# Latent attention of a decoder block: item scores over four PSUM banks, chunks of row maxima over three

**Profiler page.** The page is one execution under the profiler, slowest core; times in us unless marked ns, Lnnn a source line. Parts: engine busy times, 40 slices in busy tenths (PEclk is TensorE's granted clock), DMA queues, the critical chain, the costliest instruction groups (busy, mean ns, idle before and its releaser), DMA issues.

```text
span 2460.2 us, 42306 instructions
## 1 busy us (share of the span) xinstructions
PE 2316.3 (94%) x15332; PEld 1542.5 (63%) x15333; DVE 1529.4 (62%) x4508; ACT 920.1 (37%) x1960; POOL 309.4 (13%) x418
## 2 busy tenths in 40 slices
PE   6999989999999999999998999999999899969997
PEld 3555665566556565665556666665556656659997
DVE  4676467856664768846664778656664678544443
ACT  3443234643441325544441335634431246512221
POOL 2000110210100111201100111211001101131111
PEclk9999999999999999999999999989999999979999
DMA  4766200004765000005664000016762000141111
GB/s 132 147 131 115 44 1 1 2 16 90 154 144 97 18 1 1 2 15 135 145 136 85 2 1 2 2 38 148 155 123 37 1 1 2 61 163 57 53 56 34
DMA packets 245152, 156.79 MB, mean 64 GB/s; under 512 B 23995, under 2 KB 236168, under 8 KB 244584
## 3 DMA queue, kind: packets, MB, share of 16 engines
q1 hardware_dynamic: 186968, 116.16, 21.3%
q10 hardware_dynamic: 53248, 25.18, 4.9%
q0 software_dynamic: 4752, 13.02, 1.6%
HBM read 39.29 MB, written 14.32 MB: 22 GB/s over the span
## 4 chain that ended last, share of the span: by engine, by line
PE 60%; SPq 16%; DVE 10%; DMA 7%; ACT 3%; issue 2%; POOL 2%; DVEq 0%; POOLq 0%; ACTq 0%
SPq L494 16%; PE ps L1340 12%; DMA arena<-arena 7%; PE ps L1370 7%; PE ps L1436 5%; PE ps L1450 5%; PE ps L1117 4%; PE ps L1305 4%; DVE arena L1619 4%; PE ps L1057 2%; PE ps L1038 2%; PE ps L993 2%; PE ps L928 2%; PE ps L1011 2%; PE ps L944 1%
## 5 line engine op out<-in xcount | busy, mean ns | idle before, releaser
L879 ACT ACTIVATE arena<-ps 128x512 f32<-128x512 f32 (+1 forms) x640 | 320.0, 552 | 282.3 <-PE ps L1340 279.6
L1340 PE MATMUL ps<-arena 32*128 32x256 f32 (+1 forms) x2560 | 386.7, 379 | 0.0
L1340 PEld LDWEIGHTS ps<-arena 32*128 32x128 f32 x2560 | 272.7, 184 | 111.9 <-issue 72.9
L1305 PE MATMUL ps<-arena 32*128 32x512 f32 (+3 forms) x1536 | 336.5, 531 | 3.9 <-ACT arena L869 3.9
L1038 PE MATMUL ps<-arena 128*128 128x512 f32 (+3 forms) x768 | 293.8, 503 | 7.6 <-ACT arena L787 4.5
L787 ACT ACTIVATE arena<-ps,neg_max 128x128 f32<-128x128 f32 (+7 forms) x256 | 189.5, 740 | 284.3 <-DVE neg_max L1604 275.0
L1057 PE MATMUL ps<-arena 128*128 128x512 f32 (+3 forms) x768 | 266.2, 493 | 22.4 <-DMA arena<-arena 20.8
L1619 DVE STREAM_TRANSPOSE arena<-arena 128x512 f32<-128x512 f32 (+3 forms) x384 | 190.5, 548 | 109.2 <-DMA arena<-arena 108.1
L1011 PE MATMUL ps<-turned_t,arena 128*128 128x512 f32 x512 | 241.2, 597 | 1.1 <-ACT turned_t L752 1.1
L1057 PEld LDWEIGHTS ps<-arena 128*128 128x128 f32 x768 | 145.8, 192 | 152.3 <-issue 108.8
L1038 PEld LDWEIGHTS ps<-arena 128*128 128x128 f32 x768 | 138.1, 195 | 148.3 <-issue 126.2
(11 more groups left out here) (218 smaller groups left out, 3238.2 us busy)
## 6 DMA issues: line engine op xcount, KB each, us to landing
arena<-arena SPq DMA_DIRECT2D x384, 128.0 KB
arena<-arena SPq DMA_DIRECT2D x384, 64.0 KB
arena<-arena ACTq DMA_DIRECT2D x128, 128.0 KB
arena<-in_w_qkv SPq DMA_DIRECT2D x32, 384.0 KB, 4.0
arena<-arena ACTq DMA_DIRECT2D x128, 64.0 KB
arena<-in_w SPq DMA_DIRECT2D x2, 4096.0 KB, 16.6
xres_ids<-sorted_res SPq DMA_DIRECT2D x35, 129.0 KB, 2.2
xin<-sorted_rows SPq DMA_DIRECT2D x35, 128.0 KB, 2.0
```

The lines of the kernel that those rows point to most:

```text
L879: nc.scalar.activation(mprobs_t[n % BUFS][:, j, 0:QUARTER + more], ps[:, item_bank(n, j), 0:QUARTER + more], ACT.Exp).then_inc(mexp_done, 1)
L1305: last = nc.tensor.matmul(ps[:, MAX_BANK[m], at:at + n], q_heads_t[rows_j, g, t * P:(t + 1) * P], k_heads_t[rows_j, g, c * BANK:c * BANK + ...
L1340: return nc.tensor.matmul(ps[:, item_bank(n, j), kb * QUARTER:kb * QUARTER + n_q], k_heads_t[rows_j, g, keys_at:keys_at + P], q_heads_t[ro ...
```

**Starting point.**

- Time, median of 3: 2456.52 us
- Profiled execution's own time, span: 2462.3 us, 2460.2 us
- PE, DVE, ACT busy over the span: 94%, 62%, 37%
- 440 to 480 us, in the first batch's items: PE, DVE, ACT busy of 40 us: 40.00, 34.44, 24.02 us
- L1340, all batches: 2560 matmuls busy; weight loads' idle until ACT L879: 386.7 us; 25.9 us in 85 times
- L1305, all batches: 1536 matmuls busy: 336.5 us
- DVE L1818 and L1813 waiting for L1305: 69.6 and 46.8 us

**Reference program.**

```python
latent = layernorm(x @ Wdkv.T, ln_g, ln_b)
k = (latent @ Wuk.T).reshape(b, t, N_HEADS, HEAD_DIM).transpose(0, 2, 1, 3)
v = (latent @ Wuv.T).reshape(b, t, N_HEADS, HEAD_DIM).transpose(0, 2, 1, 3)
q = apply_rope(q)
k = apply_rope(k)
scores = jnp.einsum('bhqd,bhkd->bhqk', q, k) / np.sqrt(HEAD_DIM)
scores = jnp.where(causal, scores, -jnp.inf)
attn = jax.nn.softmax(scores, axis=-1)
out = jnp.einsum('bhqk,bhkd->bhqd', attn, v).transpose(0, 2, 1, 3).reshape(b, t, D_MODEL)
```

**Change tried.** The round of three banks that the items' scores use becomes a round of four (bank 6 is added), so that each head always has the same bank; the chunks' round of four banks loses bank 6. The first 12 chunk slots of a batch use seven banks in turn as before. All waits follow from these tables; the order of the instructions stays.

```diff
-CHUNK_BANKS = (0, 1, 2, 6)
+CHUNK_BANKS = (0, 1, 2)
...
-        bank = m % 7 if m < WIDE else CHUNK_BANKS[m % 4]
+        bank = m % 7 if m < WIDE else CHUNK_BANKS[m % 3]
...
-ITEM_BANKS = 3
+ITEM_BANKS = 4
```

**Effect.** Slower: a run takes 0.68% more time than it did.

The changed kernel takes 2474.2 us (median of 9 runs, 2465.42 to 2489.11) against 2456.68 us before (9 runs, 2449.13 to 2466.3). The ratio is 1.0068, with a 95% interval of 1.0048 to 1.0088: 17.5 us slower by the medians. The profiled execution took 2480.8 us, with a span of 2478.8 us.

The account below looks back on a forecast made before the run. TensorE was taken to bound the items, its time set by how long blocks behind a pair's first are held. Terms of -16 us and +21 to +27 us gave about 7 us slower: 2463 us, between 2436 and 2482 us.

Parts of the forecast that it names:

- the turns: Transposed maxima in the chunks' banks: the second chunk behind each waits 0.2 to 0.3 us longer, 12 to 18 us lost.
- narrow chunks: Item pairs that run with narrow chunks: as the hold on the exponential goes, they give back perhaps 6 us.
- pairs without chunks: Item pairs where no chunks run: some 40 held pairs in four batches give back about 0.25 us each, 10 us.
- the leading chunks: The 22 chunks that lead each batch: they end one reduction later in each batch, 3 us lost.
- The two holds: In item pairs: the second head's wait for the exponential is traded for the second chunk's wait for an earlier reduction.
- full pairs: Item pairs with full chunks: held 0.1 us longer in one pair, not in the next, so they come out even.
- VectorE's side work: Row statistics and normalisation on VectorE: less well buffered with the chunks' three banks, some 6 us lost.

**Why the direction was right and the size too small.**

**The main cause.** The change slows the kernel by 0.68% (2474.2 against 2456.68 us), because a chunk of scores now waits for VectorE's reduction of the chunk three slots earlier instead of four. The item blocks that stand behind that chunk in TensorE's queue go out only after it: in an ordinary pair the reduction ended at 478.00, the chunk went out at 478.06 and the blocks at 478.17. The chunks' round of three, put in alone, cost more than the whole change: 2489.29 us against 2455.84 us; the fourth item bank gives a part of it back. With reductions over half the columns (a full block then takes 0.42 us instead of 0.69 us), the changed kernel took 2432.23 us against 2450.07 us for the kernel before with the same reductions. So whether the change gains or loses hangs on the length of the reductions.

**How much of this was foreseen.** The forecast set 16 us given back against 21 to 27 us lost, about 7 us slower (the middle of that sum is 8 us). The direction is in part luck. With the turns at the 6 us that a run later gave them, and every other term as forecast, the sum would have been -1 us. It came out slower, and by more, because three terms missed to the other side: narrow chunks, pairs without chunks, and the leading chunks.

**The two holds, and full pairs that come out nearly even: right.** The forecast was that the second head's wait for the exponential goes, and that the second chunk of a pair then waits for the reduction of the first chunk of the pair before, 0.1 us longer in one pair and not at all in the next. The trace agrees, but for one reading: the first reduction of the pair, with its accumulator read, ended at 473.81 before the change, and not near 473.87. A full pair that took 1.33 us takes 1.40 us, and the one behind it 0.04 us less. Over 22 full pairs of a batch that stand behind no turn and near no narrow chunks, the loss is 0.5 to 0.7 us, about 0.03 us each. Idle time of the items' weight loads for the exponential fell from 25.9 to 6.7 us; that of the chunks' for the reductions rose from 15.0 to 32.1 us.

The Trainium skill, "TensorEngine Tiling (Array Packing)", section "Key Properties", says that different tiles can load weights and multiply in parallel. The trace agrees: with the shorter reductions the products of a pair's chunks and items start within 0.01 us (481.78 and 481.79) and run side by side, and the whole pair takes 1.08 us. The same list says that a change of the tiling mode drains the engine; the 0.41 us of idle load time where a pair begins behind products of another tiling fits that, but no run here isolates it.

**Pairs with narrow chunks: wrong, the largest miss.** They were to give back 6 us, for which the forecast gave no reason. In the third quarter of the queries, one chunk in three holds a block of 128 and one of 256 keys. TensorE is quick with them, but VectorE needs an operation and a read of the accumulator for each block. From the timeline after:

```profile
425.22 0.35 DVE L1818 CUSTOM_DVE_ANT_0 arena<-ps,causal_wide,arena 128x128 f32<-128x128 f32 x1 [0.29 <-PE ps L1305]
...
425.49 0.08 DVE L1818 DVE_READ_ACCUMULATOR2_ANT arena<- 128x1 f32 x1
425.49 0.48 DVE L1818 CUSTOM_DVE_ANT_0 arena<-ps,causal_wide,arena 128x256 f32<-128x256 f32 x1
...
425.81 0.18 PEld L1340 LDWEIGHTS ps<-arena 32*128 32x128 f32 x1 [0.41 <-issue]
...
426.37 0.40 PEld L1340 LDWEIGHTS ps<-arena 32*128 32x128 f32 x2
...
426.89 0.16 PEld L1370 LDWEIGHTS ps<-arena,mv_rows 128*32 128x32 f32 x8
```

The next chunk's reduction starts at 425.90, so this one of 384 columns occupied VectorE for 0.68 us, as long as a plain reduction of 512 (1.29 us for two). TensorE's pair takes 1.08 us (425.81 to 426.89), and 0.88 us before (424.71 to 425.59). The five pairs around such a place lose about 0.4 us together, three times in a batch (row statistics left aside): some 5 us lost in four batches, not 6 us gained. With the reductions over half the columns the change still made the second narrow pair 0.1 to 0.2 us longer, which fits, as VectorE's two operations for such a chunk remain. The pairs at the narrow chunks of the first quarter do give something back, but only 0.1 us at each of three places, 1 us in all.

**Pairs without chunks: mis-sized, 4 us instead of 10.** These are the tail of a batch, behind its last chunk. The forecast set a held pair of 1.13 us against an unheld one of 0.85 us. But the one of 0.85 us belongs to an item on the diagonal, whose second blocks are 128 queries wide instead of 256 (its exponentials took 0.87 us for two, and those of the other pair 1.09 us). An unheld pair of full width takes 1.06 us, as the chain shows after the change; before, such pairs took between 1.07 and 1.29 us. The tails fell by 1.0 to 1.1 us in each batch, where 11 such pairs at 0.25 us would have been 2.7 us.

**Turns: mis-sized, 6 us instead of 12 to 18.** Mechanism and place were right. Of the 13 turns among the item pairs with chunks, three cost 0.27 to 0.45 us in the first batch. But nine cost 0.02 to 0.15 us, and the pair behind one often wins part back: in the last batch the 13 pairs with a turn lost 1.95 us together and the pairs behind them won back 1.12 us, so 3 us in four batches. In a kernel with three banks for chunks and three for items, moving the turns to a bank of their own made the stages 6 us shorter in all, 1 us of it in the leads.

**VectorE's side work: right in size.** It was put at 6 us. With three chunk banks and three item banks, a batch with row statistics has a mixed stretch 1.9 us longer than the last batch, which has none (125.4 against 123.5 us); with four the difference was 0.3 us (118.7 against 118.4). Three batches give 5 us, and the changed kernel itself gives the same once the two lower-clock starts are taken off. The part of the normalisation was not told apart.

**The leading chunks: 3 us forecast, 6 us measured.** At full clock each lead, from a batch's first chunk to its first item, grew from 18.3 to 19.8 us. One reduction (0.69 us) more to wait for was counted, and the stage lost about as much as two. With reductions over half the columns it grew by 0.4 us alone (18.3 to 18.7), so the reductions set this loss too; which waits in the lead make it up stays open.

These parts overlap: the 6 us of the turns hold a share of the leads, and each stretch around narrow chunks begins right behind a turn's pair. Counted without overlap, by the starts of all item pairs in the traces before and after, four batches give (the pairs of the last batch, which has no row statistics, counted four times, and the statistics as what the other three have beyond it):

| part | us |
|---|---|
| leads, at full clock | +6.0 |
| stretches around narrow chunks (third quarter) | +5.0 |
| row statistics | +5.3 |
| full pairs elsewhere | +2.9 |
| pairs with a turn and the pair behind, elsewhere | +1.6 |
| first three pairs of a batch; of this the lower clock | +2.3; 1.5 |
| narrow pairs of the first quarter | -1.0 |
| last pair with chunks | +0.9 |
| tails | -4.2 |

That is 19 us, the sum of the stages. It says where the time is lost. That the reductions are the reason was shown by shortening them all at once; the narrow chunks and the statistics were not taken out by a run of their own.

**What to carry to other kernels.**

When two consumers share the banks of PSUM, compare for each the distance of its round with the slowest service of its consumer, from the start of the write to the end of the read, side work and special slots included. An average busy share (VectorE 34 of 40 us here) does not show it. In these traces the wait of one stream also held whatever stood behind it in TensorE's queue. Price a narrow tile by what its consumer takes for it, operation by operation, not by its columns, and compare a held stretch only with an unheld one of the same shapes.

**What was not expected of the hardware.**

The granted clock falls to its lower level (0.50 of 2.4 GHz, that is 1.2 GHz) in some leads and not in others with the same instructions. From the kernel before, in stretches of 4 us (columns: busy time of PE, PEld, DVE, ACT and POOL, granted clock, DMA share, GB/s), the leads of the second and then of the third batch:

```profile
907.00:911.00 4.00, 3.31 (x16) 1.51 (x15) 2.21 (x10) 1.15 (x3) 0.00 (x0) 0.95 0.00 0
911.00:915.00 4.00, 4.00 (x9) 0.99 (x10) 0.69 (x3) 0.00 (x0) 0.00 (x0) 0.50 0.01 4
...
1447.00:1451.00 4.00, 3.31 (x14) 1.28 (x12) 2.24 (x8) 1.07 (x2) 0.00 (x0) 1.00 0.00 0
1451.00:1455.00 4.00, 4.00 (x17) 1.21 (x16) 2.40 (x9) 0.00 (x0) 0.00 (x0) 1.00 0.02 4
```

TensorE was busy for 3.31 of 4 us in the first row of both. In the second batch the clock fell in this row (0.95), its lead ran on at half clock for a time, and it took 23.1 us; the lead of the third took 18.3 us. The Trainium skill, "TensorE: Matmul & The Clock Gate", part 1, says that the clock gate gives these two levels, half and full; the stretches here, at 0.50 and 1.00, agree. Before and after the change two of four leads fell (after it they took 26.0 us), so the number of falls does not explain the change's 17.5 us, though where the clock had fallen the lead grew by 2.9 us instead of 1.5, and the mixed stretch behind it by 0.7 us more. Such a fall cost 5 to 7 us in most leads of this study (1.6 us in one), which is of the size of the spread between runs of one kernel (2449 to 2466 us). For differences below that, the lengths of the stages tell more than the medians.
